# Zero-padded 128-row down products in an expert-block loop, with scatters, routing steps, gathers and norms regrouped

### Which function is being tuned?

```python
x = x + tanh(g_xattn[0]) * hyena(layernorm(x), k, bias, ctx)          # stage A
x = x + tanh(g_ffn[0]) * ffn0(layernorm(x), ...)                      # stage B
x = x + tanh(g_xattn[1]) * mha(layernorm(x), ctx, ctx)                # stage C, 16 heads
x = x + tanh(g_ffn[1]) * ffn1_lora(layernorm(x), ...)                 # stage D

def ffn0(x, Wr, Wg, Wu, Wd, Sg, Su, Sd, Wsg):       # E = 8 experts, F = 176, FS = 704
    probs = softmax(x @ Wr); w, sel = top_k(probs, 2)
    C = sum_k w_k * one_hot(sel_k, 8)
    expert_out[e] = (silu(x @ Wg[e]) * (x @ Wu[e])) @ Wd[e]
    moe = einsum('te,eth->th', C, expert_out)
    shared = (silu(x @ Sg) * (x @ Su)) @ Sd
    return moe + sigmoid(x @ Wsg) * shared
```

### Which lines change?

The unused rows of the second halves of the down weights (`dH1`, `dL1`) and the unused columns of `bh` are zeroed on GpSimd, and the second turn and the down product of each block use 128 rows instead of 48. The eight scatters of the first four token tiles go one by one behind weight chunks 2 to 9 instead of all ahead of chunk 2. Route and table steps on VectorE are taken in portions of 5 and 7 (4 and 7) instead of 17 (9), some of them ahead of `b_low`. The gathers of a group are issued in pairs of token tiles, with a semaphore for each tile; the first group's attention norms run in two pairs, after the last `b_low`, and TensorE turns them after the last shared down product instead of two down products before.

```diff
@@ -339,7 +339,8 @@
             sem("bh_ready"))
         bh_turned, bhH_ready, bhL_ready, bdown_ready, y_made = (
             sem("bh_turned"), sem("bhH_ready"), sem("bhL_ready"), sem("bdown_ready"), sem("y_made"))
-        gathered = [sem("gathered0"), sem("gathered1")]
+        gathered = [[sem(f"gathered{r}_{i}") for i in range(BG)] for r in range(2)]
+        pads_zeroed = sem("pads_zeroed")
         kbd_zeroed, qT_turned, qT_ready = sem("kbd_zeroed"), sem("qT_turned"), sem("qT_ready")
         kbd_loaded = [sem("kbd_loaded0"), sem("kbd_loaded1")]
         va_loaded = [sem("va_loaded0"), sem("va_loaded1")]
@@ -607,6 +609,13 @@
             for g in range(G):
                 a_adds(g, g + 1 < G)
 
+            nc.gpsimd.memset(dH1.bitcast(F32), 0.0).then_inc(pads_zeroed, 1)
+            pool.wait_ge(wL_ready, SJ)
+            pool.wait_ge(z2_ready, 1 + NH0 * G)
+            pool.wait_ge(a_done, 1 + 2 * G)
+            nc.gpsimd.memset(dL1.bitcast(F32), 0.0).then_inc(pads_zeroed, 1)
+            for u in range(2):
+                nc.gpsimd.memset(bh[:, u, EF:], 0.0).then_inc(pads_zeroed, 1)
             pool.wait_ge(y_ready, 1 + NH0 * G)
             nc.gpsimd.memset(zeros, 0.0).then_inc(zeros_ready, 1)
             nc.gpsimd.iota(first_blk, [[1, NBLK]], base=0, channel_multiplier=0,
@@ -621,8 +630,8 @@
                 h, l, src = expert_chunk(c)
                 nc.gpsimd.tensor_tensor(l, src, h.bitcast(F32), ALU.subtract).then_inc(xsL_ready, 1)
 
-            def scatter(b):
-                for r in range(2):
+            def scatter(b, rs=(0, 1)):
+                for r in rs:
                     nc.gpsimd.indirect_dma_start(
                         out=x_d[:, :], out_offset=bass.IndirectOffsetOnAxis(ap=slots[:, b, r:r + 1], axis=0),
                         in_=row_of(b), in_offset=None).then_inc(rows_scattered, 16)
@@ -632,15 +641,15 @@
                 nc.gpsimd.indirect_dma_start(
                     out=X[:, b], out_offset=None, in_=y_d[:, :],
                     in_offset=bass.IndirectOffsetOnAxis(ap=y_slots[:, b, r:r + 1], axis=0),
-                    compute_op=ALU.add).then_inc(gathered[r], 16)
+                    compute_op=ALU.add).then_inc(gathered[r][b % BG], 16)
 
             experts_low(0)
             experts_low(1)
-            pool.wait_ge(slots_ready, 1)
-            for b in range(BG):
-                scatter(b)
             for c in range(2, NCHUNK):
                 experts_low(c)
+                if c == 2:
+                    pool.wait_ge(slots_ready, 1)
+                scatter((c - 2) // 2, (c % 2,))
             pool.wait_ge(slots_ready, 2)
             for b in range(BG, B):
                 scatter(b)
@@ -658,11 +667,12 @@
                 if g == PRE and PRE < G - 1:
                     zero_keys()
                 pool.wait_ge(b_done, 1 + 2 * (g + 1))
-                for b in range(g * BG, (g + 1) * BG):
-                    gather(b, 0)
-                pool.wait_ge(gathered[0], 16 * BG * (g + 1))
-                for b in range(g * BG, (g + 1) * BG):
-                    gather(b, 1)
+                for i in (0, 2):
+                    gather(g * BG + i, 0)
+                    gather(g * BG + i + 1, 0)
+                    for k in (i, i + 1):
+                        pool.wait_ge(gathered[0][k], 16 * (g + 1))
+                        gather(g * BG + k, 1)
 
             def split_low1(g, r):
                 n = 2 * g + r
@@ -731,8 +741,10 @@
 
             def c_norm_one(g, b):
 
-                if b == 0:
-                    act.wait_ge(ln_ready, LN_C + g + 1)
+                if g == 0 and b % 2 == 0:
+                    act.wait_ge(ln_ready, LN_C + b // 2 + 1)
+                elif g and b == 0:
+                    act.wait_ge(ln_ready, LN_C + g + 2)
                 t = bass.ds(g * BG + b, 1)
                 nc.scalar.activation(qn[:, b:b + 1, :], X[:, t, :], ACT.Identity, bias=cnb[:, t], scale=crs[:, t]
                                      ).then_inc(vN_ready, 1)
@@ -784,6 +796,8 @@
                 for i in range(c + 1):
                     before[i % 2] += 1 if i < 6 else 8 if i < 8 else EJ - 8
                 act.wait_ge(xs_loaded[c % 2], 16 * before[c % 2])
+                if c >= 8:
+                    act.wait_ge(pads_zeroed, 4)
                 h, l, src = expert_chunk(c)
                 nc.scalar.activation(h, src, ACT.Copy).then_inc(xsH_ready, 1)
 
@@ -810,10 +824,10 @@
                         b_high_x(g + 1)
                     b_high(n - 1)
                     b_side(n)
-                    if g == G - 1 and j == SJ - 1:
-                        for b in range(BG):
-                            c_norm_one(0, b)
                 b_high(SJ * g + SJ - 1)
+                if g == G - 1:
+                    for b in range(BG):
+                        c_norm_one(0, b)
 
             def blk_high_x(i):
                 act.wait_ge(bx_turned, i + 1)
@@ -1396,6 +1410,11 @@
                 return norm_steps(hi - lo, lambda b: X[:, lo + b], cst[:, lo:hi], cmv[:, lo:hi], cvar[:, lo:hi],
                                   ctmp[:, lo:hi], crs[:, lo:hi], cnb[:, lo:hi], HD ** -0.5)
 
+            def rows_complete(g, lo=0, hi=BG):
+
+                for i in range(lo, hi):
+                    dve.wait_ge(gathered[1][i], 16 * (g + 1))
+
             def b_finish(g):
                 dve.wait_ge(down_done, 1 + SJ * (g + 1))
                 for i in range(BG):
@@ -1411,9 +1430,9 @@
                 if n in (6, 7, 8):
                     logits_copy(n - 5)
                 if n >= 9:
-                    route.take(17)
-                if n >= 11:
-                    table.take(9)
+                    route.take(7)
+                if n >= 12:
+                    table.take(7)
 
             def b_group(g, norm, route, table):
                 for j in range(1, SJ):
@@ -1421,11 +1440,12 @@
                     b_hidden(n)
                     if j == SJ - 1 and g + 1 < G:
                         b_low_x(g + 1)
+                    if n >= 9:
+                        route.take(5)
+                    if n >= 13:
+                        table.take(4)
                     b_low(n - 1)
                     b_side(n, norm, route, table)
-                    if g == G - 1 and j == SJ - 1:
-                        dve.wait_ge(gathered[1], 16 * BG)
-                        c_norm(0, BG).take_all()
                 b_low(SJ * g + SJ - 1)
 
             def blk_low_x(i):
@@ -1507,7 +1527,7 @@
             def c_steps(g, more):
                 norm = Steps()
                 if g + 2 < G:
-                    dve.wait_ge(gathered[1], 16 * BG * (g + 3))
+                    rows_complete(g + 2)
                     norm = c_norm(BG * (g + 2), BG * (g + 3))
                 if not more:
                     dve.wait_ge(qT_turned, BG * G)
@@ -1755,11 +1775,15 @@
                 b_group(g, norm, route, table)
                 if g + 1 < G:
                     b_hidden(SJ * (g + 1))
+                else:
+                    for i in (0, 2):
+                        rows_complete(0, i, i + 2)
+                        c_norm(i, i + 2).take_all()
                 b_finish(g)
             dve.wait_ge(b_done, 1 + 2 * G)
 
             nc.vector.memset(OT, 0.0).then_inc(ot_zeroed, 1)
-            dve.wait_ge(gathered[1], 16 * BG * 2)
+            rows_complete(1)
             norm = c_norm(BG, 2 * BG)
             norm.take(4)
             c_shift(0, 0)
@@ -1943,10 +1967,10 @@
 
                 if 6 <= n < 9:
                     b_logits(n - 5)
+
+            def b_side_late(n):
                 if n == 11:
                     b_totals()
-
-            def b_side_late(n):
                 if n == 4:
                     b_turn(1)
                 if 6 <= n < 8:
@@ -1959,13 +1983,6 @@
                     n = SJ * g + j
                     b_gate_up(n)
                     b_side(n)
-                    if g == G - 1 and j == SJ - 1:
-                        pe.wait_ge(vN_ready, BG * (2 * G + 1))
-                        for b in range(BG):
-                            for k in range(DT):
-                                mm = nc.tensor.transpose(bank[2][:, b * D + k * P:b * D + (k + 1) * P],
-                                                         qn[:, b, k * P:(k + 1) * P], ident[:])
-                            mm.then_inc(qT_turned, 1)
                     if j >= 2:
                         b_down(n - 2)
                     b_side_late(n)
@@ -1998,8 +2015,9 @@
                 pe.wait_ge(bh_ready, i + 1)
                 if i >= 2:
                     pe.wait_ge(bhL_ready, i - 1)
+                pe.wait_ge(pads_zeroed, 4)
                 nc.tensor.transpose(HT[i % 2][:, 0:P], bh[:, i % 2, 0:P], ident[:])
-                nc.tensor.transpose(HT[i % 2][0:EK, P:2 * P], bh[:, i % 2, P:EF], ident[:]).then_inc(bh_turned, 1)
+                nc.tensor.transpose(HT[i % 2][:, P:2 * P], bh[:, i % 2, P:], ident[:]).then_inc(bh_turned, 1)
 
```

(16 more changed lines are left out.)

### What did one profiled run look like?

The page is one execution under the profiler, slowest core; times in us unless marked ns, Lnnn a source line. Parts: engine busy times, 40 slices in busy tenths (PEclk is TensorE's granted clock), DMA queues, the critical chain, the costliest instruction groups (busy, mean ns, idle before and its releaser), DMA issues.

```text
span 935.2 us, 13155 instructions
## 1 busy us (share of the span) xinstructions
PE 787.5 (84%) x4214; PEld 610.4 (65%) x4214; DVE 569.5 (61%) x1206; ACT 309.0 (33%) x539; POOL 252.6 (27%) x252
## 2 busy tenths in 40 slices
PE   3887996848797999999995779898869899999995
PEld 2565775647686667666664546565547788788884
DVE  5888888432743333333324468888746876867854
ACT  2110010353422222222111356776723534334331
POOL 2979777362372000000007671101100000000000
PEclk9999999888897776776668769999869999999997
DMA  7110100231142121211106452121010101101000
GB/s 259 68 51 23 46 12 1 70 124 41 58 145 64 56 61 51 64 53 53 52 25 107 93 79 82 49 83 44 1 46 1 46 1 29 41 22 46 23 1 23
DMA packets 42923, 51.25 MB, mean 55 GB/s; under 512 B 7088, under 2 KB 36976, under 8 KB 42224
## 3 DMA queue, kind: packets, MB, share of 16 engines
q1 hardware_dynamic: 36720, 41.98, 14.4%
q0 software_dynamic: 6144, 8.52, 4.5%
HBM read 36.88 MB, written 13.59 MB: 54 GB/s over the span
## 4 chain that ended last, share of the span: by engine, by line
PE 45%; DVE 13%; POOL 8%; DMA 6%; issue 5%; ACT 4%; SPq 1%; DVEq 0%; ACTq 0%; POOLq 0%
PE bank L2141 20%; PE bank L2013 8%; PE bank L1992 6%; POOL x_d L626 4%; POOL X L632 3%; PE bank L1922 3%; DVE A L1485 3%; DMA A<-x_d 2%; DVE small L1475 2%; PE bank L2062 2%; DMA X<-y_d,A 2%; ACT A L873 1%; PE bank L1979 1%; PE bank L2048 1%; DMA A<-rows_d 1%
## 5 line engine op out<-in xcount | busy, mean ns | idle before, releaser
L2141 PE MATMUL bank<-R 128*128 128x512 f32 (+3 forms) x1080 | 221.4, 365 | 22.2 <-DVE R L1597 6.3
L2141 PEld LDWEIGHTS bank<-R 128*128 128x128 f32 (+1 forms) x1080 | 183.2, 193 | 57.6 <-issue 8.2
L632 POOL DMA_INDIRECT X<-y_d,A x32 | 49.7, 1553 | 222.0 <-DMA y_d<-A 202.0
L2013 PE MATMUL bank<-R 128*128 (+1 forms) x195 | 79.8, 451 | 1.2 <-DVE R L1445 1.0
L1922 PE MATMUL bank<-R 128*128 128x512 f32 x264 | 71.4, 425 | 5.3 <-DVE R L1375 4.3
L1992 PE MATMUL bank<-R 128*128 x234 | 68.8, 450 | 5.1 <-issue 5.0
L2013 PEld LDWEIGHTS bank<-R 128*128 128x128 f32 (+1 forms) x195 | 46.1, 236 | 32.9 <-issue 21.7
L1922 PEld LDWEIGHTS bank<-R 128*128 128x128 f32 x264 | 53.6, 209 | 17.2 <-issue 4.4
L1454 DVE TENSOR_SCALAR A<-bank,A 128x256 f32<-128x256 f32 x39 | 18.9, 483 | 70.8 <-PE bank L2013 70.8
L1830 PE MATMUL bank<-A 128*128 128x256 f32 x128 | 43.0, 418 | 22.2 <-issue 11.6
L584 POOL TENSOR_TENSOR A<-A 128x256 f32<-128x256 f32 x64 | 57.0, 890 | 13.1 <-DVE A L1138 12.9
(11 more groups left out here) (271 smaller groups left out, 1372.6 us busy)
## 6 DMA issues: line engine op xcount, KB each, us to landing
A<-x_d SPq DMA_DIRECT2D x39, 132.0 KB, 2.1
y_d<-A SPq DMA_DIRECT2D x39, 128.0 KB, 1.7
A<-rows_d SPq DMA_DIRECT2D x4, 1024.0 KB, 4.6
A<-in_w SPq DMA_DIRECT2D x8, 480.0 KB, 3.6
A<-in_w SPq DMA_DIRECT2D x5, 512.0 KB, 3.7
A<-in_ctx_one SPq DMA_DIRECT2D x8, 272.0 KB, 3.6
A<-in_ctx_half SPq DMA_DIRECT2D x8, 256.0 KB, 2.7
A<-in_ctx_nat SPq DMA_DIRECT2D x4, 512.0 KB, 3.7
```

What stands on the lines that cost most here:

```text
L632: nc.gpsimd.indirect_dma_start(out=X[:, b], out_offset=None, in_=y_d[:, :], in_offset=bass.IndirectOffsetOnAxis(ap=y_slots[:, b, r:r + 1], ...
L2013: mm = nc.tensor.matmul(DB[i % 2][:, 0:D], hX[0:rows, i % 2, a0:a0 + P], w[0:rows, bass.ds(at, D)], start=(m == 0), stop=(m == 5))
L2141: mm = nc.tensor.matmul(dst, a, m, start=start and n == 0, stop=stop and n == len(prods) - 1, skip_group_check=skip)
```

### How fast was the old version?

| what | value |
|---|---|
| time, median of 3 runs | 929.43 us (926.53 to 930.01) |
| the profiled execution's own time, and its span | 936.89 us, 935.2 us |
| TensorE, VectorE, ScalarE, GpSimd busy | 787.5, 569.5, 309.0, 252.6 us |
| mean granted TensorE clock | 0.878 |
| block loop, first turn to last output scaled | 291.5 to 487.4 us, 39 blocks |
| down products of the blocks (L2013), matmuls | x195, 79.8 us, mean 451 ns |
| gate and up of the blocks (L1992), matmuls | x234, 68.8 us, mean 450 ns |
| scatters of 4 and of 12 token tiles on GpSimd | 185.9 to 196.0 us, 251.8 to 285.0 us |
| gathers (L632), first issue | 489.9 us |

### What was predicted before the run?

The prediction took TensorE to bound the block loop, the stretch that matters most. Savings of 39 us (loop), 5 us (scatters) and 6 us (gathers) sum to 50 us, from 929 to 880 us, in a range of 852 to 906.

### Faster or slower?

The kernel now needs 4.1% less time.

| what | before | after |
|---|---|---|
| time, median | 929.72 us (926.53 to 939.75, 4 runs) | 893.18 us (890.36 to 896.59, 4 runs) |
| ratio after to before | | 0.9591, 95% interval 0.9509 to 0.9673 |
| the profiled execution's own time, and its span | 936.89, 935.2 us | 894.95, 893.2 us |
| TensorE busy, mean granted clock | 787.5 us, 0.878 | 724.9 us, 0.920 |
| block loop, first turn of the first block to last output | 290.4 to 487.3, 196.9 us | 292.1 to 441.6, 149.5 us |

A forecast was written before the change was run, and what follows sets the result against it.

The forecast's parts named there:

- Gaps come from changing heights: Block loop's down product: alternating row counts keep weight loads from hiding; 128 rows throughout cut six matmuls from 1.86 to 0.8 us at full clock.
- TensorE as the limit of the old loop: Loop over 39 blocks, 5.0 us each: TensorE, busy 37.95 of 40 us at mean clock 0.72, was taken as the limit.
- Loop saving, 39 us predicted: Block loop: 128 rows throughout save 1.25 us a block, 49 us in 39 blocks, less 10 us, leaving 39 us.
- The 10 us taken off for loads: Block loop: part of the 49 us is lost, as a block's load is issued only after the output five blocks earlier.
- Scatters spread between the weight splits, 5 us: Ahead of the loop: eight early scatters, 10 us on GpSimd, delay weight splits and TensorE; spreading them gives about 5 us.
- Gathers in pairs, 6 us: At the end: pairing saves about 2 us in each group's gathers; the third group lands 5 to 6 us sooner.
- The sum: Whole kernel: 39 us from the loop, 5 from scatters and 6 from gathers make 50 us, 929 to 880 us.

### Why the time came out where it did, and where the reasons were wrong

The main cause of the 4.1% is the padding of the down product's short half to 128 rows: alone it takes the kernel from 934.71 to 891.17 us, ratio 0.956; all the rest of the change alone gives 1.0005. The six matmuls of a block's down product, of 128 and 48 rows by turns, went from 1.84 to 0.82 us at full clock (2.4 GHz), and the loop over 39 blocks ran at full clock nearly throughout instead of switching to half of it (1.2 GHz). A second edit, the load of each block issued one block earlier, tells the two apart; the loop in four profiles:

| loop, us (mean clock from 310 us on) | rows alternate 128 and 48 | all 128 rows |
|---|---|---|
| loads issued as in both versions | 196.9 (0.69) | 147.8 (0.97) |
| loads issued one block earlier | 142.0 (0.97) | 119.1 (1.00) |

With the earlier loads, and the clock near full on both sides, padding saves 142.0 - 119.1 = 22.9 us of the loop, and 885.96 - 865.14 = 20.8 us of the time (the 119.1 also holds the regroupings, which alone gave a ratio of 1.0005). With the loads as they were it saves 49.1 us of the loop, and TensorE's clock is 0.97 instead of 0.69. One stretch lets us estimate what of it is the clock's. With the second half padded to 64 rows the gaps stayed, the loads were as before, and from 322 to 348 us the clock was at 1.00: six steps took 3.98 us each. The padded kernel, at full clock too, took 3.63 us a step (15 steps from 376.62 to 431.09 us). By these rows 39 steps differ by some 14 us without the clock, and the other 35 us of the 49.1 are the clock's; that is an estimate from one stretch of each.

- **Gaps come from changing heights.** The prediction read the 0.2 to 0.3 us ahead of each weight load as the price of alternating row counts, and let the six matmuls fall from 1.86 to 0.8 us at full clock and from 3.06 to 1.6 us at half. Right: they fell from 1.84 to 0.82 and from 2.90 to 1.44 us. With the same 48-row products, but grouped so that the height changes twice a block and not six times, the kernel took 907.71 us against 934.71; 48-row loads then start 0.12 us apart. Padded to 64 rows, the heights still alternating, the gaps stayed at 0.22 us and nothing was gained (942.44 us). The Trainium skill, "TensorEngine Tiling (Array Packing)", section "Key Properties", says that changing the tiling mode, and not just the tile, drains TensorE; by that rule, the trace agrees, if 128 rows and 48 or 64 rows are two such modes, which no run here tests by itself.
- **TensorE as the limit of the old loop, since it was busy 37.95 of 40 us: the step that failed.** At a mean clock of 0.72 that share was a mixture of full-clock steps, held up by late loads, and of half-clock steps of 5.57 us, which did fill TensorE. The prediction took the clock as given, and priced products at the mean of both levels. But loads issued one block earlier, and nothing else, took the kernel to 885.96 us and the loop to 142.0 us, its down products as slow as ever: 3.33 us a step at full clock. In the kernel before, the turns (transposes of a block's rows, the first work on a load) had waited only 3.8 us for loads in the whole loop, in waits of up to 1.0 us, and the gate-and-up products behind late turns another 5.0 us. Each of the ten falls of the clock between 300 and 470 us came in such an idle or less than 0.7 us behind it; with the loads a block earlier there was neither such an idle nor a fall from 298 to 422 us. The Trainium skill, "TensorE: Matmul & The Clock Gate", section "A second HAM failure mode: psum-queue depth-cycling", tells of a kernel whose short idles between groups of matmuls make the clock go to and fro; the trace before agrees, with six gate-up products at 1.25 us and soon after at 2.11 us. The changed kernel does not follow that picture: it idles more often, and its clock was at 0.96.
- **What the padding does to the clock.** Neither late loads nor gaps bring the clock down alone: padded, with its turns waiting 14.2 us for loads, the loop runs at 0.97; unpadded with loads on time it is at 0.97 too. With both, it is at 0.69. Why the clock falls for the two together and not for either was not tested.
- **Loop saving, 39 us predicted (49 less 10 for loads): 47.4 us measured, 49.1 with the padding alone.** The number came near by two errors that partly cancel: the clock's rise was left out, and the loads were taken too lightly. At full clock throughout, the saving of 1.02 us a block would be 40 us of the loop; by the estimate above the loads let only some 14 us of it through, and the clock gave some 35. That the size came near is in part luck. The 10 us taken off for loads was of the right kind: after the change a step takes 3.8 us, held by the round from an output over the next load to its turn; issuing loads a block earlier gives 28 us more (865.14 us), a step of 2.8 us. Even there the padding shortens a step by 0.5 us (3.33 to 2.83), not by 1.02: gate and up now begin 0.48 us behind the turn instead of 0.14, for which no cause was tested.
- **Scatters spread between the weight splits, 5 us: not there.** TensorE did run ahead, busy 19.40 of 25 us instead of 13.83 between 200 and 225 us. But the last 24 scatters wait for the chosen slots, and taken in smaller portions the choice was slower: from the last logits to the slots VectorE took 20.2 us instead of 16.6 (19.5 with everything but the padding). The scatters began at 254.9 us instead of 251.8, and the loop at 292.1 instead of 290.4. With everything but the padding the loop began at 288.0 us, with the padding alone at 293.6; what the padding does ahead of the loop was not taken apart.
- **Gathers in pairs, 6 us: not there.** The first group took 17.1 us to the next group's first issue instead of 17.3: one wait a group became two shorter ones. The second took 20.0 instead of 17.0, with a gather of 7.3 us just behind the start of the last stage's weight transfers, and the third group's eight issues took 3 us less in return (13.7 from first to last instead of 16.8). It landed 57.1 us after the loop, as before (57.4); five kernels without the pairs lie at 55.9 to 57.4, and two others with them at 56.2 and 56.6.
- **The sum.** 50 us were predicted. The two profiled executions differ by 42.0 us: 11 us never came, the loop gave 8 us more, 1.7 us went at its start and 4.0 us behind the gathers. The medians differ by 36.5 us (929.72 to 893.18); the profiled execution of before was itself 7 us over its median. The 4.0 us behind the gathers (394.5 against 390.5 us) are no effect of the change that these profiles show: with the padding alone that part took 392.3 us, and with other unpaired kernels up to 397.4.

### What carries over to other kernels?

Look at the granted clock before calling a busy TensorE the limit: where it is between the two levels, find steps at full clock and ask what ends their waits. Here idles of under 1 us stood ahead of half-clock steps that took 5.57 us instead of 3.33, and one small edit, loads a block earlier, was worth as much as the whole change. Where matmuls of few columns like these (256) alternate between row counts, keep the rows of successive ones the same, by zero padding or by grouping products of one height, and do not price an early scatter or gather by its own length when a later step waits for something else.

### What did the runs show of the hardware that was not expected?

- A change of row count between matmuls costs a weight load its overlap: starts 0.32 us apart instead of 0.12 us at full clock, and it is the same for 64 and for 48 rows beside 128 (gaps of 0.22 us at the low clock).
- A TensorE whose turns waited 14.2 us for loads kept a mean clock of 0.97, and one with 3.8 us of such waits, but with the gaps inside its down products, 0.69; with the gaps and the loads on time it was 0.97. At the low level it was recorded busy without a break: 12.00 of 12 us between 444 and 456 us of the kernel before, at a clock of 0.50.
